# The embedding loop with the normalised row made by ScalarE, three gathered-row buffers and the tiles written out

## The diff under test

There are three buffers of `w_row` and of its row numbers, each with semaphores of its own, so a gather waits for the store and the normalisation of the tile three back, not two. VectorE makes minus the mean times the reciprocal root (`sd[:, 4:5]`) in a new small operation, and ScalarE writes `xn` with scale and bias, after `xh` of the tile before. VectorE's refinement waits for the `xn` of the tile before, as it overwrites what ScalarE reads. All engines have the loop over tiles written out 16 times, with constants in the waits in place of register values, and without the counting of passed waits.

```diff
-        w_row = [sb(f"w_row{b}", [P, D]) for b in range(2)]
+        w_row = [sb(f"w_row{k}", [P, D]) for k in range(3)]
...
-        sd = sb("sd", [P, 4])
+        sd = sb("sd", [P, 5])
...
-            def gather_w(t, b, before):
-
-                after_plainly(pool, passed, w_in[b], 16 * before)
-                pool.tensor_copy(row_w[b][:], rows[:, bass.ds(t, 1), 0:1].rearrange("p a k -> p (a k)")).then_inc(row_w_copied, 1)
-                after(pool, xn_ready, t - 1)
-                after(pool, h_stored[b], 16 * before)
-                after_plainly(pool, passed, row_w_copied, t + 1)
+            def gather_w(t):
+                b = t % 3
+                pool.tensor_copy(row_w[b][:], rows[:, t, 0:1]).then_inc(row_w_copied, 1)
+                after(pool, xn_ready, t - 2)
+                after(pool, h_stored[b], 16 * (t // 3))
+                pool.wait_ge(row_w_copied, t + 1)
...
@@ vector @@
-            def tile(i):
-                ln.begin(i)
-                for b in range(2):
-                    t = 2 * i + b
...
-                    ln.link(ins)
-                    after_plainly(dve, passed, half_ready, t + 1)
...
-                    ln.link(ins, plainly=True)
...
-                    ln.link(dve.reciprocal(sd[:, 2:3], sd[:, 3:4]))
-                    after(dve, xt_done, t - 1)
-                    dve.tensor_scalar(xn[b][:], w_row[b][:], mv[:, 0:1], sd[:, 2:3], ALU.subtract, ALU.mult
-                                      ).then_inc(xn_ready, 1)
-                    if b == 1:
-                        split_xt(t - 1, 0, (t - 1) * P)
-                    elif not (isinstance(i, int) and i == 0):
-                        split_xt(t - 1, 1, (t - 1) * P)
-            repeat(dve, NT // 2, tile, 2)
+            for t in range(NT):
+                b, row = t % 2, w_row[t % 3]
+                if t + 1 < NT:
+                    low_at(t + 1, 1 - b)
+                dve.wait_ge(w_in[t % 3], 16 * (t // 3) + 16)
...
+                ln.link(ins)
+                dve.wait_ge(half_ready, t + 1)
...
+                after(dve, xn_ready, t)
+                ln.link(dve.reciprocal(sd[:, 2:3], sd[:, 3:4]))
+                dve.scalar_tensor_tensor(out=sd[:, 4:5], in0=mv[:, 0:1], scalar=-1.0, in1=sd[:, 2:3],
+                                         op0=ALU.mult, op1=ALU.mult).then_inc(sd_ready, 1)
+                if t:
+                    split_xt(t - 1, 1 - b, (t - 1) * P)
             split_xt(NT - 1, 1, (NT - 1) * P)
...
@@ scalar @@
-            def tile(i):
-                for b in range(2):
-                    t = 2 * i + b
-                    if not last_tile(t):
-                        high_at(t + 1, 1 - b)
-                    act.wait_ge(var_ready, t + 1)
-                    act.activation(sd[:, 1:2], sd[:, 0:1], ACT.Sqrt).then_inc(root_ready, 1)
-                    if b == 1:
-                        high_xt(t - 1, 0, (t - 1) * P)
-                    elif not (isinstance(i, int) and i == 0):
-                        high_xt(t - 1, 1, (t - 1) * P)
-            repeat(act, NT // 2, tile, 2)
+            for t in range(NT):
+                b = t % 2
+                if t + 1 < NT:
+                    high_at(t + 1, 1 - b)
+                act.wait_ge(var_ready, t + 1)
+                act.activation(sd[:, 1:2], sd[:, 0:1], ACT.Sqrt).then_inc(root_ready, 1)
+                if t:
+                    high_xt(t - 1, 1 - b, (t - 1) * P)
+                after(act, xt_done, t - 1)
+                act.wait_ge(sd_ready, t + 1)
+                act.activation(xn[b][:], w_row[t % 3][:], ACT.Identity, bias=sd[:, 4:5], scale=sd[:, 2:3]).then_inc(xn_ready, 1)
             high_xt(NT - 1, 1, (NT - 1) * P)
```

More of the change, by code:

```diff
@@ L117, in phase_embed @@
         rows = sb("rows", [P, NT, 3], I32)
-        row_w = [sb(f"row_w{b}", [P, 1], I32) for b in range(2)]
+        row_w = [sb(f"row_w{k}", [P, 1], I32) for k in range(3)]
         row_a = [sb(f"row_a{b}", [P, 2], I32) for b in range(2)]
@@ L141, in phase_embed @@
         row_a_copied = sem("row_a_copied")
-        w_in = [sem(f"w_row_in{b}") for b in range(2)]
+        w_in = [sem(f"w_row_in{k}") for k in range(3)]
         a_in = [sem(f"a_row_in{b}") for b in range(2)]
@@ L149, in phase_embed @@
         h_ready = sem("h_ready")
-        h_stored = [sem(f"h_stored{b}") for b in range(2)]
+        h_stored = [sem(f"h_stored{k}") for k in range(3)]
         var_ready = sem("var_ready")
         root_ready = sem("root_ready")
+        sd_ready = sem("sd_ready")
         xn_ready = sem("xn_ready")
@@ L159, in phase_embed @@
         block = ctx.enter_context(nc.Block())
-        def last_tile(t):
-            return isinstance(t, int) and t == NT - 1
         @block.sync
@@ L167, in _ @@
             sp.dma_start(lb_raw[:], a["lora_b"]).then_inc(lb_in, 16)
-            def tile(i):
-                for b in range(2):
-                    t = 2 * i + b
-                    after(sp, h_ready, t + 1)
-                    sp.dma_start(a["h_dram"][bass.ds(t, 1)].rearrange("a p d -> (a p) d"), w_row[b][:]).then_inc(h_stored[b], 16)
-            repeat(sp, NT // 2, tile)
-            for b in range(2):
-                sp.wait_ge(h_stored[b], 16 * NT // 2)
+            for t in range(NT):
+                sp.wait_ge(h_ready, t + 1)
+                sp.dma_start(a["h_dram"][t], w_row[t % 3][:]).then_inc(h_stored[t % 3], 16)
+            for k in range(3):
+                sp.wait_ge(h_stored[k], 16 * len(range(k, NT, 3)))
         @block.gpsimd
@@ L185, in _, with gather_a @@
             pool.wait_ge(rows_ready, 1)
-            def gather_a(t, b, before):
-                after_plainly(pool, passed, a_in[b], 32 * before)
-                pool.tensor_copy(row_a[b][:], rows[:, bass.ds(t, 1), 1:3].rearrange("p a k -> p (a k)")).then_inc(row_a_copied, 1)
+            def gather_a(t):
+                b = t % 2
+                pool.tensor_copy(row_a[b][:], rows[:, t, 1:3]).then_inc(row_a_copied, 1)
                 after(pool, at_done, t - 1)
-                after_plainly(pool, passed, row_a_copied, t + 1)
+                pool.wait_ge(row_a_copied, t + 1)
                 for k, (table, dst) in enumerate(((a["tok_a1"], a_row[b][:, 0:R]), (a["tok_a2"], a_row[b][:, R:LORA * R]))):
@@ L195, in gather_a @@
                                             ).then_inc(a_in[b], 16)
-            def gather_w(t, b, before):
-                after_plainly(pool, passed, w_in[b], 16 * before)
-                pool.tensor_copy(row_w[b][:], rows[:, bass.ds(t, 1), 0:1].rearrange("p a k -> p (a k)")).then_inc(row_w_copied, 1)
-                after(pool, xn_ready, t - 1)
-                after(pool, h_stored[b], 16 * before)
-                after_plainly(pool, passed, row_w_copied, t + 1)
+            def gather_w(t):
[4 more added lines that the diff above has]
+                pool.wait_ge(row_w_copied, t + 1)
                 pool.indirect_dma_start(w_row[b][:], None, a["tok_w"], bass.IndirectOffsetOnAxis(ap=row_w[b][:, 0:1], axis=0)
                                         ).then_inc(w_in[b], 16)
-            gather_a(0, 0, 0)
-            def tile(i):
-                for b in range(2):
-                    t = 2 * i + b
-                    if not last_tile(t):
-                        gather_a(t + 1, 1 - b, i + b)
-                    gather_w(t, b, i)
-            repeat(pool, NT // 2, tile, 2)
+            gather_a(0)
+            for t in range(NT):
+                if t + 1 < NT:
+                    after(pool, a_in[(t + 1) % 2], 32 * ((t + 1) // 2))
+                    gather_a(t + 1)
+                after(pool, w_in[t % 3], 16 * (t // 3))
+                gather_w(t)
         @block.vector
         def _(dve):
-            passed = nc.alloc_semaphore("passed2")
             idx = Chain(dve, idx_step)
@@ L230, in _ @@
             dve.tensor_tensor(lb_l[:], lb_raw[:], wide(lb_h[:]), ALU.subtract).then_inc(lb_split, 1)
-            ln = Chain(dve, ln_step, passed)
+            ln = Chain(dve, ln_step)
             def split_xt(t, b, col):
                 after(dve, xt_high, t + 1)
-                dve.tensor_tensor(xl[:, :, bass.ds(col, P)], p_xt[b][:], wide(xh[:, :, bass.ds(col, P)]),
+                dve.tensor_tensor(xl[:, :, col:col + P], p_xt[b][:], wide(xh[:, :, col:col + P]),
                                   ALU.subtract).then_inc(xt_split, 1)
@@ L280, in _ @@
-            repeat(dve, NT // 2, tile, 2)
+            for t in range(NT):
+                b, row = t % 2, w_row[t % 3]
+                if t + 1 < NT:
+                    low_at(t + 1, 1 - b)
+                dve.wait_ge(w_in[t % 3], 16 * (t // 3) + 16)
+                for k in range(2):
+                    n = slice(k * HALF, (k + 1) * HALF)
+                    dve.wait_ge(lora_done, 2 * t + k + 1)
+                    ins = dve.scalar_tensor_tensor(out=row[:, n], in0=p_lora[:, n], scalar=TOK_SCALE, in1=row[:, n],
+                                                   op0=ALU.mult, op1=ALU.add)
```

(33 more changed lines are left out.)

## The program it belongs to

```python
result = weight[x]                                   # V, D = 8000, 1024
for A, Bm, m in ((lora_A_cl, lora_B_cl, cl_mask), (lora_A_lm, lora_B_lm, lm_mask),
                 (lora_A_cl_prime, lora_B_cl_prime, cl_prime_mask)):
    after_A = A[x * m]                               # rows of 128
    result = result + 2.0 * jnp.einsum('bsr,rd->bsd', after_A, Bm)
h = result
m = jnp.mean(h, axis=-1, keepdims=True); v = jnp.var(h, axis=-1, keepdims=True)
normalised = (h - m) / jnp.sqrt(v + 1e-5)            # goes, transposed, to attention
h = h + attention(normalised)
h = h + ffn(layernorm(h))
```

## The kernel as it stood

| what | value |
|---|---|
| time, median of 3 runs | 2341.65 us (2340.12 to 2342.88) |
| profiled execution: time, span | 2343.31 us, 2341.6 us |
| granted TensorE clock, mean of the span | 0.973 |
| embedding stage: last `xl` done | about 131 us from the start |
| busy in 60 to 90 us: PE, DVE, ACT, POOL | 23.92, 26.53, 6.07, 15.71 us of 30 |
| granted clock in 60 to 90, 90 to 120, 120 to 150 us | 1.00, 0.94, 0.72 |
| two `p_lora` matmuls, start to start: at 98.73 us, at 104.55 us | 0.43 us, 0.23 us |
| `wq_h` by ScalarE, 128x1024 from SBUF, mean of one | 1048 ns |
| longest wait of GpSimd for a store of `h` before it gathers `w_row` | 5.3 us |

### Its profile

How to read it: one execution, slowest core, us unless ns; L and a number is a source line. 1 busy time by engine, 2 the same in 40 slices (tenths; PEclk the granted TensorE clock), 3 DMA queues, 4 the chain that set the end, 5 groups by cost and what they waited for, 6 DMA issues and landing times. The chain is left out here.

```text
span 2341.6 us, 43052 instructions
## 1 busy us (share of the span) xinstructions
PE 2238.4 (96%) x15680; PEld 1617.5 (69%) x15680; DVE 1349.8 (58%) x2718; ACT 885.3 (38%) x1760; POOL 1093.5 (47%) x1107
## 2 busy tenths in 40 slices
PE   6879999999969999999999999999999799969999
PEld 5668888888855666666666666666666488858887
DVE  6842222322217877777877777777777333354553
ACT  2211111111104666666666666666666511121100
POOL 5400000000005887888888888888788532211221
PEclk9989999999987999999999999999999899979999
DMA  5532333333242322322322322312311211130000
GB/s 165 176 131 73 100 111 112 116 101 99 69 112 46 66 58 42 66 52 48 66 48 52 66 44 56 66 39 61 66 34 34 99 37 45 45 101 36 36 36 36
DMA packets 70162, 166.67 MB, mean 71 GB/s; under 512 B 10460, under 2 KB 27868, under 8 KB 63708
## 3 DMA queue, kind: packets, MB, share of 16 engines
q1 hardware_dynamic: 62952, 140.30, 22.9%
q0 software_dynamic: 7040, 24.12, 3.4%
HBM read 104.84 MB, written 59.02 MB: 70 GB/s over the span
## 5 line engine op out<-in xcount | busy, mean ns | idle before, releaser
L787 DVE TENSOR_REDUCE top<-p_s 128x1 f32<-128x512 f32 (+3 forms) x1280 | 701.1, 603 | 203.0 <-PE p_s L932 110.7
L878 ACT ACTIVATE pt<-p_t 128x512 f32<-128x512 f32 (+3 forms) x1280 | 612.6, 534 | 262.4 <-PE p_t L979 137.1
L761 POOL TENSOR_TENSOR acc<-pt 128x512 f32<-128x512 f32 (+3 forms) x416 | 473.0, 1137 | 114.5 <-ACT pt L878 114.4
L929 PE MATMUL p_s<-ks,qs 100*128 100x512 f32 (+3 forms) x1280 | 460.9, 421 | 21.4 <-DMA qs<-rows_scratch 19.9
L766 POOL TENSOR_TENSOR acc<-acc,pt 128x512 f32<-128x512 f32 (+3 forms) x384 | 422.9, 1101 | 74.6 <-ACT pt L878 51.7
L976 PE MATMUL p_t<-qs,ks 100*128 100x512 f32 (+3 forms) x1280 | 448.6, 400 | 1.2 <-ACT pt L878 0.5
L1007 PE MATMUL p_o<-pt,vs 128*32 128x256 f32 (+1 forms) x4608 | 402.2, 371 | 1.1 <-POOL acc L766 1.1
L1012 PE MATMUL p_o<-acc,ones 128*1 128x256 f32 (+1 forms) x1600 | 379.7, 374 | 0.0
L929 PEld LDWEIGHTS p_s<-ks,qs 100*128 100x128 f32 x1280 | 239.4, 197 | 120.2 <-DVE top L787 57.7
L98 PE MATMUL p_y<-xh,wq_h 128*128 128x512 f32 x768 | 302.9, 394 | 9.8 <-DVE wq_l L479 9.8
L100 PE MATMUL p_y<-xh,wq_l 128*128 128x512 f32 x768 | 300.1, 391 | 0.0
(11 more groups left out here) (157 smaller groups left out, 2999.2 us busy)
## 6 DMA issues: line engine op xcount, KB each, us to landing
qs<-qh_scratch SPq DMA_DIRECT2D x64, 256.0 KB
ks<-kh_scratch SPq DMA_DIRECT2D x64, 256.0 KB
wq_raw<-in_w_qkv POOLq DMA_DIRECT2D x24, 512.0 KB, 4.2
h_scratch<-w_row SPq DMA_DIRECT2D x16, 512.0 KB, 3.9
qh_scratch<-y_h SPq DMA_DIRECT2D x32, 256.0 KB, 2.6
ql_scratch<-y_l SPq DMA_DIRECT2D x32, 256.0 KB, 3.3
kh_scratch<-y_h SPq DMA_DIRECT2D x32, 256.0 KB, 2.6
kl_scratch<-y_l SPq DMA_DIRECT2D x32, 256.0 KB, 3.3
```

The source lines that it names most:

```text
L761: two = pool.tensor_tensor(to[:, cols[1]:], tiles[0][:, cols[1]:], tiles[1][:, cols[1]:], ALU.add)
L787: dve.tensor_reduce(top[:, t, c // CHUNK:c // CHUNK + 1], p_s[buf][:, 0:width], AX_X, ALU.max).then_inc(item_used, 1)
L878: act.activation(pt[s % plan.RAW][:, c:], p_t[(N * h + s) % plan.BUFS][:, c:], ACT.Exp).then_inc(exp_done, 1)
L929: last = pe.matmul(p_s[buf][:, c - c0:c - c0 + n], qs[b][0:KR, base:base + P], ks[b][0:KR, c:c + n], start=True, stop=(c + n <= base))
```

## Timing with the edit

New time over old: 0.997, so close to no change.

The changed kernel takes 2333.39 us (median of 16 runs, 2328.95 to 2336.58) against 2339.97 us for the kernel before in the same runs (16 runs, 2334.54 to 2342.88). The ratio is 0.997, with a 95% interval from 0.9963 to 0.9977: 7 us faster, between 5.4 and 8.7. Single runs of either kernel spread over some 8 us, as much as the change is worth, so in what follows the times of whole kernels give the verdict and the profile of the stage gives the sizes.

What follows compares the result with a forecast made beforehand. The prediction took VectorE to bound the embedding and summed -4 (written-out code) - 1.5 (moved xn) - 3 (third buffer) + 0.5 (last tile) = -8 us, so 2333.6 us, between 2328.5 and 2339.5.

Steps and rivals of the forecast that it cites:

- VectorE bounds the stage, and a gain there comes off the end: In the embedding, VectorE is busy 26.53 of 30 us from 60 to 90 us; gains come off the end.
- Written-out code gives 0.34 us for each of 12 tiles, 4 us: Embedding tiles on VectorE: 6.62 us inside the loop, 6.28 mostly written out; about 12 tiles gain 0.34, some 4 us.
- The moved row comes back as a wait: Before at_l, VectorE waits about 0.3 us for at_h behind ScalarE's xn; it gets 0.1 a tile, 1.5 in all.
- The third buffer saves 3 us: In the embedding, gathers go a tile earlier; of VectorE's 8.5 us of waits at w_row, 3 us are saved.
- The last tile's row comes 0.5 us later: On ScalarE the last tile's xn comes about 0.5 us later, and that is exposed.
- The way to a slower kernel: Later xn lengthens TensorE's pause before transposes, clock falls; four tiles, 3.6 us more each, give 2348 us; chance slower 0.04.

## Looking back

### Why the time came out so

**Main cause.** The kernel became faster because a gather of word rows no longer waits for the store of the tile two back, and because the tiles, once rows are there in time, run without the loop's extra waits. Moving the normalised row `xn` to ScalarE gave nothing. The time from the first tile's variance operation (VectorE's small operation ahead of the root) to the last tile's, called the stretch here, fell from 101.34 to 93.91 us, 7.43 us. The third buffer, with the tiles still in a loop, took it to 96.59 (-4.75); writing the tiles out as well took it to 93.60 (-2.99); moving the normalised row on top of both took it to 93.91 (+0.31). The first of these steps is not quite clean: that kernel loops over twelve tiles in rounds of six, where the kernel before loops over ten in rounds of two. With two buffers put back in the changed kernel the whole kernel took as long as the kernel before, ratio 1.0 (0.9991 to 1.0009).

**Why the two parts belong together.** Writing the tiles out with two buffers brought 1.06 us of the stretch, with three buffers 2.99. In the written-out kernel with two buffers and the normalised row on VectorE, a store of `h` is issued about 0.8 us before a tile's variance operation, and VectorE wants the rows of the tile two later 2.9 us before that tile's own. With tiles of 6.28 us the store and the gather behind it have 0.8 + 2 x 6.28 - 2.9 = 10.5 us. The store took 4.6 us (median of the kernel with only the tiles written out) and up to 5.9, the gather 4.9 us from issue to landing: the medians leave 1.0 us, and the longer stores leave nothing. With tiles of 6.6 us there are 0.6 us more. Faster tiles leave the ring of buffers, the two that are used in turn, less time, which is why the gain came back as waits. A third buffer adds a whole tile. That it is the wait for the store was shown with the same kernel, its store made to read another tile and the wait left out: the stretch fell from 100.28 to 92.64 us.

**Point by point.**

- *VectorE bounds the stage, and a gain there comes off the end.* Right. VectorE was busy for 25 us of every 30 after the change, and the next stage began 5.76 us earlier, of 7 us (5.4 to 8.7) for the whole kernel.
- *Written-out code gives 0.34 us for each of 12 tiles, 4 us.* Mechanism right, size too large. The loop of the kernel before holds ten tiles, not twelve (two pairs of tiles stand ahead of it and one behind), and the measured worth was 2.99 us with three buffers. With two it was 1.06. The sum treated this term as independent of the buffers, which it isn't. The price of a tile was about right: the twelve looped tiles of the kernel with three buffers take 4.0 us more than twelve tiles of 6.28 us, 0.33 each. With three buffers the written-out kernel did not get all of it, as five of its tiles are 0.16 to 0.20 us longer, 0.96 in all, by a longer `xn` on VectorE, which the last section describes.
- *The moved row comes back as a wait before the low part of the transposed low-rank rows (`at_l`), and leaves 0.1 us a tile, 1.5 us in all.* The wait was forecast at 0.3 us and was 0.42 in nearly every tile; the forecast's own terms leave 0.46 (0.81 us given up, less 0.25 for the new small operation, less the 0.1 kept), so the 0.3 was a slip that the sum did not use. The step that failed is the length of `xn` on ScalarE, put at 1.05 us like a plain copy of that size; it took 1.24. `at_h`, made behind it, was forecast to end 2.85 us after the variance operation and ended 2.95 after it. So `at_l` starts at 2.98 us, where it was 2.94, and a tile gains nothing from it. Over the stretch 0.31 us were lost: from the first tile's variance to the second's it takes 6.28 us against 5.15 with the row on VectorE, as VectorE has no `xl` there to fill the wait and idles 1.69 us; the later tiles win 0.8 us back, because with the row on VectorE five of them are 0.2 us longer, and because the last one, which has no `at_l`, takes 5.36 us against 5.82. Another 0.7 us are lost behind the last variance operation. That the order on ScalarE makes the wait was shown by making the high part (`at_h`) ahead of `xn`: the wait went, a tile fell from 6.33 to 5.82 us, and the kernel to 2326.88 us against 2341.62 for the kernel before in the same runs, ratio 0.9937 (0.9923 to 0.995).
- *The third buffer saves 3 us.* Mis-sized, too small: 4.75 us with the tiles in a loop (and two more of them looped than before) and 6.68 with the tiles written out. The prediction took 3 us of the waits that the kernel before shows behind its first tile, and those were 4.3 us; a faster VectorE met more of them.
- *The last tile's row comes 0.5 us later.* Right in kind: from the last variance operation to the last `xl` it takes 6.91 us, before 6.22, 0.7 more.
- *The way to a slower kernel: TensorE waits longer for its transposes and the granted clock falls.* It did not happen. The clock was granted in full from 30 to 110 us, where the kernel before had 0.94, 1.00 and 0.91 in the same three windows. TensorE's long waits were those for the late `a_row`, whose gather stands behind that of `w_row` in GpSimd's order, and these went. In the kernel before the clock stood at the lower of its two levels (1.2 GHz) behind two such waits, of 2.31 us at 48.76 and of 2.04 us at 97.01; matmuls of the product then began 0.43 us apart in place of 0.23, and VectorE waited 0.92 and 0.42 us for the products. So 1.3 of the 4.3 us of waits passed through the clock. That it fell because of those waits is argued from their order in time; no run isolates it. The second case, in the kernel before:

```profile
97.01 0.64 PE L327 MATMUL p_at<-ident,a_row 128*128 128x128 f32 x3 [2.04 <-DMA a_row<-in_tok_a,row_a]
98.31 0.63 PE L100 MATMUL p_lora<-lb_h,at_l 128*128 128x512 f32 x1
98.73 0.63 PE L98 MATMUL p_lora<-lb_h,at_h 128*128 128x512 f32 x1
...
103.31 0.69 DVE L253 SCALAR_TENSOR_TENSOR w_row<-p_lora,w_row 128x512 f32<-128x512 f32 x1 [0.42 <-PE p_lora L100]
```

The windows of the changed kernel (us, busy time and count of each engine, clock, DMA share, GB/s):

```profile
30.00:60.00 30.00, 27.14 (x140) 21.09 (x139) 25.14 (x58) 13.64 (x20) 15.47 (x25) 1.00 0.69 205
60.00:90.00 30.00, 27.33 (x137) 21.24 (x136) 25.02 (x58) 13.68 (x20) 15.73 (x24) 1.00 0.68 199
90.00:110.00 20.00, 18.00 (x94) 13.96 (x92) 17.00 (x38) 8.21 (x12) 5.96 (x10) 1.00 0.59 188
```

The forecast of 2333.6 us met the measured 2333.39, but from a base of 2341.65: it forecast a gain of 8 us and the measured one is 7. It comes so near by luck: the base was 1.7 us above the 2339.97 of the larger sample, one term was too small and two were too large. Taken in the order buffer, code, row, the buffer was too small by 1.8 us, the code too large by 1.0 and the moved row by 1.8; taken with the code first, the buffer was too small by 3.7 us and the code too large by 2.9.

What stays open: whether the last microsecond of the whole kernel's gain, beyond the 5.76 us by which the next stage began earlier, is anything but scatter. From the last `xl` to the first `y` of the next stage it takes 14.7 to 17.4 us over the eight kernels measured, so the 5.76 is itself no sharper than about a microsecond. And what the third buffer alone is worth with exactly the loop of the kernel before was not measured.

### What to carry to other kernels

- When work moves from the bounding engine to another, follow the receiving engine's order to the next thing that the bounding engine waits for. Here moving 0.8 us a tile was worth nothing behind one order of ScalarE's instructions and about 0.5 us a tile behind another.
- A ring of buffers (buffers used in turn) has a budget: tiles ahead times the length of a tile, against store, issue and landing. Work it out with the tile length after the change. Where it has no margin, any speed-up of the tiles comes back as waits, and the worth of a buffer and of faster tiles can't be added up from separate prices.
- A long idle time of the engine that issues gathers is no cause. Ask whether what it issues lands before it is wanted.

### What the runs showed of the hardware

**An activation with a scale and a bias per partition is longer than a plain copy.** ScalarE took 1244 ns for `xn`, 128x1024 from SBUF with both, and 1048 ns for `wq_h`, a copy of the same size from SBUF without: 196 ns. The two also differ in their function (Identity and Copy) and in the output's type (f32 and fp32r), and no run here tells these apart. The Trainium skill, in "ScalarE: Activation LUTs", section "What ACT_TABLE_LOAD costs", gives 186 ns and 0.833 ns an element for an activation with immediates and about 93 ns more for each [128,1] operand; an estimate by that page is 1039 ns for the copy and 1225 for `xn`. The traces agree with both estimates within 20 ns.

**VectorE's `xn` and GpSimd's issue of a gather hold each other up.** These are readings of the changed kernel with `xn` put back on VectorE. `xn` takes 0.81 us in most tiles. In the five tiles of 6.44 to 6.48 us it starts 0.43 to 0.49 us into the issue of an `a_row` gather and takes 0.98 to 1.03 us (66.61 us, the issue running from 66.17 to 67.13). Not every overlap costs: one `xn` that starts 0.62 us into an issue takes 0.84, and at 47.74, where the issue had begun 0.11 us before, `xn` took 0.81 and the issue 1.04. Three issues start in the first 0.32 us of an `xn`: `xn` then keeps its length (0.81 to 0.84 us), and two of the issues are stretched, to 1.50 us at 60.48 and to 1.31 at 41.79; the one at 54.14 took 0.95. The Trainium skill, in "Advanced Engine Details and Errata", section "Mode Summary", says that VectorE's second SBUF port is shared with GpSimd, so that instructions of the two-port modes and GpSimd's block each other. The trace agrees as far as it goes: `xn` reads and writes SBUF alone, and 1024 elements in 0.81 us are more than one a cycle at the clock of 0.96 GHz that the Trainium skill gives in "VectorE: DVE Perf Modes", section "Specifications". No run here tells the port from another cause.

**What a loop costs VectorE.** With three buffers and `xn` on VectorE, eight of twelve looped tiles took 6.53 to 6.55 us and a written-out one 6.28, with the same operations: 0.25 us a tile for waits against registers, the counting of passed waits and the loop itself. The first two tiles of a round took more, 7.01 and 6.70 us in one round and 6.72 and 6.62 in the other, so that the mean over the twelve is 0.33 us a tile. The runs don't tell the three causes apart.
